# Attention loop written out, bank count carried through the groups, low halves moved between additions

## What was changed

`groups` calls `body` for all 32 groups with plain numbers, without a loop instruction. `bank` and `bank_free` count the blocks through all groups, so that block n always has bank n modulo 3 and waits for block n - 3. In the projection the loop over the batches on VectorE is written out, and the low half of a tile is taken while the tile just before it is added, between that tile's rows 2 and 3; before, it was taken after all four rows of the tile two places before it. The loops over batches on ScalarE and TensorE stay.

```diff
@@ -740,20 +740,13 @@
         full, summed = sem("projection_full"), sem("summed")
         block = ctx.enter_context(nc.Block())
 
-        def bank(k):
-
-            return 1 if k == PER_GROUP - 1 else k % 3
+        def bank(g, k):
+
+            return (PER_GROUP * g + k) % 3
 
         def bank_free(g, k):
 
-            before = {0: 4, 1: 2, 2: 4, PER_GROUP - 1: 2}.get(k, 3)
-            return lin(g, PER_GROUP, k - before + 1)
-
-        def scored(g, c):
-
-            if isinstance(g, int):
-                return PER_GROUP * g + c
-            return (g[0] * 2) * (g[1] * PER_GROUP // 2) + (g[2] * PER_GROUP + c)
+            return PER_GROUP * g + k - 2
 
         def slot(g, n):
             return g % n if isinstance(g, int) else g[2] % n
@@ -772,12 +765,7 @@
 
             body(-2, range(X_LATE, UNITS))
             body(-1, range(UNITS))
-            body(0, range(UNITS))
-            body(1, range(UNITS))
-            with eng.Fori(0, (GROUPS - 4) // 4) as m:
-                for o in range(2, 6):
-                    body((m, 4, o), range(UNITS))
-            for g in range(GROUPS - 2, GROUPS):
+            for g in range(GROUPS):
                 body(g, range(UNITS))
 
         def exists(g):
@@ -935,7 +923,7 @@
                         wait(act, added, lin(g, 2 * (POOLED - 1), (POOLED - 1) * q + max(j, 1)))
                     else:
                         wait(act, d_full, lin(g, 2, q + 1))
-                nc.scalar.activation(pr[:, w % 8, h, :], psS[:, bank(HG * w + h), :], ACT.Exp,
+                nc.scalar.activation(pr[:, w % 8, h, :], psS[:, bank(g, HG * w + h), :], ACT.Exp,
                                      scale=keep["scal"]["escale"]).then_inc(exp_done, 1)
 
             def high_tile(b, f):
@@ -982,7 +970,7 @@
                 h, t, kh = r // per_head, r % per_head // 2, r % 2
                 if r == 0:
                     wait(dve, nm_ready, lin(n, 1, -1))
-                nc.vector.tensor_reduce(mx[:, slot(n, 2), h, t, kh:kh + 1], psX[:, bank(r), :], axis=AX.X, op=ALU.max).then_inc(max_done, 1)
+                nc.vector.tensor_reduce(mx[:, slot(n, 2), h, t, kh:kh + 1], psX[:, bank(n, r), :], axis=AX.X, op=ALU.max).then_inc(max_done, 1)
 
             def negate(n):
                 dve.wait_ge(max_done, lin(n, PER_GROUP, PER_GROUP))
@@ -1020,9 +1008,9 @@
                 dve.wait_ge(ot_hi, lin(b, 2, f + 1))
                 nc.vector.tensor_tensor(otl[f], ot[f], oth[f], ALU.subtract).then_inc(ot_lo, 1)
 
-            def add_tile(b, f):
+            def add_tile(b, f, rows):
                 dve.wait_ge(y_loaded[f], lin(b, 16, 16))
-                for i in range(4):
+                for i in rows:
                     dve.wait_ge(full, lin(b, 8, 4 * f + i + 1))
                     nc.vector.scalar_tensor_tensor(y[f][:, i, :], ps[:, i, :], keep["scal"]["oscale"], y[f][:, i, :],
                                                    ALU.mult, ALU.add).then_inc(summed, 1)
@@ -1031,22 +1019,22 @@
             low_tile(0, 0)
             low_tile(0, 1)
             invert(GROUPS - 1, 1)
-            with dve.Fori(0, B - 1) as b:
+            for b in range(B):
                 for f in range(2):
-                    add_tile((b, 1, 0), f)
-                    low_tile((b, 1, 1), f)
-            for f in range(2):
-                add_tile(B - 1, f)
+                    add_tile(b, f, (0, 1, 2))
+                    if b + f > 0 and (b, f) != (B - 1, 1):
+                        low_tile(b + f, 1 - f)
+                    add_tile(b, f, (3,))
 
         @block.tensor
         def _(pe):
             def scores(g, w, h):
                 hf, i = divmod(w, KT_N)
-                wait(pe, exp_done, scored(g, bank_free(0, HG * w + h)))
+                wait(pe, exp_done, bank_free(g, HG * w + h))
                 if w == 0 and h == 0:
                     pe.wait_ge(aug_loaded, lin(g, 32, 32))
                     pe.wait_ge(ones_loaded[slot(g, 2)], turn(g, 16) + 16)
-                nc.tensor.matmul(psS[:, bank(HG * w + h), :], kT[0:AUG, slot(g, 4), h, i:L:KT_N],
+                nc.tensor.matmul(psS[:, bank(g, HG * w + h), :], kT[0:AUG, slot(g, 4), h, i:L:KT_N],
                                  qT[0:AUG, slot(g, 4), h, hf * BANK:(hf + 1) * BANK], start=True, stop=True).then_inc(s_full, 1)
 
             def outputs(g, w):
@@ -1067,7 +1055,7 @@
                 if r % per_head == 0:
                     pe.wait_ge(qk_loaded[slot(n, 2)][h], turn(n, 32) + 32)
                 wait(pe, max_done, bank_free(n, r))
-                nc.tensor.matmul(psX[:, bank(r), :], qT[0:STACK, slot(n, 4), h, t * P:(t + 1) * P],
+                nc.tensor.matmul(psX[:, bank(n, r), :], qT[0:STACK, slot(n, 4), h, t * P:(t + 1) * P],
                                  kT[0:STACK, slot(n, 4), h, kh * BANK:(kh + 1) * BANK], start=True, stop=True).then_inc(x_full, 1)
 
             def maxima_rows(g):
```

## The computation

```python
def attention(xn, W_qkv, W_o):               # Q, K, V: 16 heads x 1024 x 32 per batch
    qkv = einsum('bld,ed->ble', xn, W_qkv).reshape(b, 3, H, L, D_H)
    Q, K, V = qkv[:, 0], qkv[:, 1], qkv[:, 2]
    attn = softmax(einsum('bhqd,bhkd->bhqk', Q, K) * D_H ** -0.5, axis=-1)
    out = einsum('bhqk,bhkd->bhqd', attn, V).transpose(0, 2, 1, 3).reshape(b, L, D_IN)
    return einsum('bld,ed->ble', out, W_o)

def ffn(xn, w_fc, w_proj):                    # bitlinear: norm, ternary weights
    return bitlinear(gelu(bitlinear(xn, w_fc)), w_proj)

xn = layernorm(x)
result = x + attention(xn, W_qkv, W_o) + ffn(xn, w_fc, w_proj)
```

## The kernel as it stood

| what | value |
|---|---|
| time, median of 3 runs | 3477.92 us (3476.27 to 3479.62) |
| the profiled execution's own time | 3480.74 us |
| its span | 3478.8 us |
| mean granted TensorE clock | 0.978 of full speed |
| TensorE busy | 3328.9 us (96%) |
| VectorE busy | 2421.4 us (70%) |
| ScalarE busy | 1993.5 us (57%) |
| GpSimd busy | 1966.7 us (57%) |

### Its profile

One profiled execution on the slowest core, in us unless ns is written; L12 is line 12 of the kernel. 1 busy time (PEld: TensorE's weight loads), 2 busy tenths in 40 slices (PEclk: granted clock), 3 DMA queues, 4 the chain that ended last, 5 costly groups with the idle time before them and its releaser, 6 DMA issues.

```text
span 3478.8 us, 56956 instructions
## 1 busy us (share of the span) xinstructions
PE 3328.9 (96%) x17648; PEld 1369.2 (39%) x17648; DVE 2421.4 (70%) x3450; ACT 1993.5 (57%) x2949; POOL 1966.7 (57%) x690
## 2 busy tenths in 40 slices
PE   3899999999999999989999999999999999999798
PEld 2444444444444444432333333333333333333233
DVE  6676666666666666668777777777777777777134
ACT  3444444444444444425777777777777777777511
POOL 0322222323323233215999898989989899899600
PEclk7899999999999999987999999999999999999999
DMA  4122222222222222233333333433433332331277
GB/s 169 73 69 90 84 93 80 87 79 88 88 88 85 83 83 84 81 85 60 81 72 68 78 72 64 84 70 66 84 70 66 77 77 66 76 76 44 71 275 259
DMA packets 376034, 308.49 MB, mean 89 GB/s; under 512 B 300672, under 2 KB 317056, under 8 KB 365440
## 3 DMA queue, kind: packets, MB, share of 16 engines
q1 hardware_dynamic: 375744, 304.69, 32.6%
HBM read 96.99 MB, written 139.46 MB: 68 GB/s over the span
## 4 chain that ended last, share of the span: by engine, by line
PE 45%; DMA 3%; issue 2%; DVE 2%; POOL 1%; ACT 1%; SPq 0%; DVEq 0%; POOLq 0%; ACTq 0%
PE outputs L1061 14%; PE es_for_maxima_and_scores L1070 13%; PE es_for_maxima_and_scores L1049 12%; PE misc L1094 5%; DVE half_maxima L985 2%; DMA k_stackT<-attention_scratch 2%; DMA out<-q_stackT 1%; POOL probs_sum L906 1%; ACT probs L938 1%; PE es_for_maxima_and_scores L1127 1%; DVE q_stackT L1027 0%; ACT k_stackT L944 0%; DMA q_stackT<-stack_scratch 0%; PE misc L1078 0%; SPq L891 0%
## 5 line engine op out<-in xcount | busy, mean ns | idle before, releaser
L985 DVE TENSOR_REDUCE half_maxima<-es_for_maxima_and_scores 128x1 f32<-128x512 f32 x2048 | 1275.4, 681 | 368.4 <-PE es_for_maxima_and_scores L1070 368.2
L938 ACT ACTIVATE probs<-es_for_maxima_and_scores,scalars 128x512 f32<-128x512 f32 x2048 | 1256.8, 690 | 420.4 <-PE es_for_maxima_and_scores L1049 420.1
L906 POOL TENSOR_TENSOR probs_sum<-probs_sum,probs 128x2048 f32<-128x2048 f32 x256 | 1163.4, 4545 | 16.9
L1070 PE MATMUL es_for_maxima_and_scores<-k_stackT,q_stackT 96*128 96x512 f16 x2048 | 802.2, 393 | 21.7 <-DMA q_stackT<-stack_scratch 11.2
L1049 PE MATMUL es_for_maxima_and_scores<-q_stackT,k_stackT 98*128 98x512 f16 x2048 | 781.9, 384 | 27.5 <-issue 18.4
L1061 PE MATMUL outputs<-probs,v_rows 128*32 128x512 f32 x4096 | 544.9, 604 | 1.2 <-ACT probs L938 0.8
L402 POOL TENSOR_TENSOR gelu_sum<-gelu_sum,gelu_out 128x1024 f32<-128x1024 f32 x96 | 254.9, 2655 | 451.5 <-ACT gelu_out L577 451.5
L1070 PEld LDWEIGHTS es_for_maxima_and_scores<-k_stackT,q_stackT 96*128 96x128 f16 x2048 | 200.0, 98 | 622.5 <-DVE half_maxima L985 467.6
L906 POOL TENSOR_TENSOR probs_sum<-probs 128x2048 f32<-128x2048 f32 x64 | 291.4, 4553 | 210.4 <-ACT probs L938 210.4
L640 PE MATMUL psA<-x_hi,ternary_fcT 128*128 128x512 f16 x1024 | 389.9, 381 | 1.5 <-DVE x_lo L448 1.4
L1049 PEld LDWEIGHTS es_for_maxima_and_scores<-q_stackT,k_stackT 98*128 98x128 f16 x2048 | 295.2, 145 | 241.3 <-ACT probs L938 46.9
(11 more groups left out here) (126 smaller groups left out, 3172.0 us busy)
## 6 DMA issues: line engine op xcount, KB each, us to landing
stack_scratch<-hi_hi_lo_hi_rows SPq DMA_DIRECT2D x32, 1536.0 KB, 5.1
stack_scratch<-hi_hi_lo_hi_rows SPq DMA_DIRECT2D x32, 576.0 KB, 5.9
v_scratch<-v_rows_out SPq DMA_DIRECT2D x32, 576.0 KB, 6.9
x_rows<-in_L_attn_x SPq DMA_DIRECT2D x16, 1024.0 KB, 4.8
x_plus_ffn_scratch<-x_rows SPq DMA_DIRECT2D x16, 1024.0 KB, 3.9
v_rows<-v_scratch SPq DMA_DIRECT2D x32, 512.0 KB, 4.0
inverse_denominators<-denominators_scratch SPq DMA_DIRECT2D x256, 64.0 KB, 2.0
attention_scratch<-out_normed SPq DMA_DIRECT2D x64, 256.0 KB, 2.1
```

The lines of the kernel that those rows point to most:

```text
L906: nc.gpsimd.tensor_tensor(acc[:, hf], pr[:, 0] if j == 1 else acc[:, hf], pr[:, j], ALU.add).then_inc(added, 1)
L938: nc.scalar.activation(pr[:, w % 8, h, :], psS[:, bank(HG * w + h), :], ACT.Exp, scale=keep["scal"]["escale"]).then_inc(exp_done, 1)
L985: nc.vector.tensor_reduce(mx[:, slot(n, 2), h, t, kh:kh + 1], psX[:, bank(r), :], axis=AX.X, op=ALU.max).then_inc(max_done, 1)
L1070: nc.tensor.matmul(psX[:, bank(r), :], qT[0:STACK, slot(n, 4), h, t * P:(t + 1) * P], kT[0:STACK, slot(n, 4), h, kh * BANK:(kh + 1) * BANK ...
```

## Forecast, written ahead of the run

TensorE was taken to bound the attention loop, so each gap counts. Jumps minus 18 us, banks minus 16 us and projection minus 5 us sum to minus 39 us: 3439 us, 3408 to 3468 in 8 of 10 cases.

## On the chip

The kernel now needs 1.1% less time.

The changed kernel takes 3439.99 us (median of 4 runs, 3437.01 to 3441.16) against 3477.1 us for the kernel before (4 runs, 3474.3 to 3479.62): 37 us less, a ratio of 0.9892 with a 95% interval of 0.9879 to 0.9904.

What follows compares the result with a forecast made beforehand.

Steps and rivals of the forecast that it cites:

- The jumps: Attention loop: six jumps back leave TensorE idle about 3 us each, 18.4 us in all; straight code: minus 18 us.
- The banks: Attention loop: bank order restarting per group costs 15 us for maxima, 9 us for scores; three banks throughout: minus 16 us.
- the two gaps: Attention loop, per group: a wait at the maxima costing about 0.47 us, and a late start of scores costing 0.28 us.
- the discount of a third: Attention loop: only two thirds of the 24 us come back, since VectorE still has the group's negation to do there.
- The projection: Projection: of TensorE's 24.1 us idle, 16.6 us is for additions queued behind a low half; moving it: minus 5 us.
- The uncovered part: Projection: row 3's matmuls, 2.6 us, must cover 3.06 us of VectorE work; about half a microsecond stays per tile, 8 us.
- The other side: Attention loop: entering new code costs 3 us in each of 28 groups, adding 66 us, about 3523 us; slower: chance 0.07.

## Afterwards

### Why the prediction was right, and where it was not

The forecast was 3439 us, the measured time 3440 us. The mechanisms in the attention loop were right, both forecast too small (34 us, where the stage gained 43.9 us); the projection was forecast to gain 5 us and lost 6 to 8 us. That these errors nearly cancelled, and the number came so near, was luck.

**Main cause.** The gain is that of TensorE's gaps in the attention loop. TensorE bounds that stage (in the changed kernel it waits there for 0.5 us in all), so each gap taken away counts in full: from the first to the last of the 32 transposes of the maxima, one per group, the stage took 1625.0 us before and 1581.1 us after, 43.9 us less, while the whole kernel gained 37 us. With the loop written out alone the stage lost 21.0 us of this, with the banks counted on top another 22.9 us.

**The jumps**, forecast at 18 us from six idle times of 3 us. With the loop written out alone the kernel took 3455.5 us instead of 3478.0 us, 22.5 us less. The term was mis-sized because only idle time was counted. After five of the six pauses the granted clock was low, 0.57 on average over 4 us at the first, and matmuls started 0.43 us apart instead of 0.22 us. Such a jump cost a group 4.3 to 4.7 us, the one jump without the drop 2.8 us: 25.6 us together, of which the straight groups, 0.18 us longer each, took some 5 us back; why they are longer is open.

**The banks**, forecast at 16 us, as two thirds of 24 us of gaps. Bank numbers counted on through all groups, on top of straight code, brought 23.3 us (3432.2 against 3455.5 us), 0.79 us per group, where the two gaps read from the trace before made 0.47 and 0.28 us. The sizes were right; the discount of a third was wrong. It supposed that VectorE's negation would keep part of the gap, but with three banks throughout TensorE waited for VectorE once in the whole loop, 0.5 us.

**The projection**, forecast at 5 us less. Here a step failed. (A tile's high half is ScalarE's cast of it, its low half VectorE's subtraction; TensorE needs both, and works on a tile in four rows, each added by VectorE.) With the old order of additions and low halves put back into the changed kernel it took 3432.2 us: the moved low halves cost 7.8 us. The forecast weighed TensorE's 24.1 us of idle time there against half a microsecond per tile, 8 us over sixteen tiles, by which row 3's matmuls are too short to cover an addition and the low half; how 5 us come out of the two it does not say. Of the 24.1 us, 7.5 us were the projection's start, which the change does not touch, and another 5.4 us a single wait; what was left was some 0.9 us in each of twelve waits. And it took the queue on VectorE for the whole cause of the additions' waits.

What the term left out is a loop through the transfers: a tile's load, its cast to the high half, its low half, the additions behind it, the store and the load that waits for that store follow each other with hardly a gap, one turn in two tiles: 22.3 us in the old order, 23.35 us in the new one, while TensorE's matmuls need 10.36 us per tile. With one addition behind the low half instead of four, the store starts 2.0 us sooner, close behind a load, and then takes 9.3 us instead of 6.8 us, the load 8.6 instead of 8.1 us. A tile grows from 11.1 to 11.65 us, some 7.7 us over the projection. That the nearness of the load slows the store is read from these orders; no run moved a store alone. TensorE feels it as a late low half: it waited 25.8 us for low halves in the new order, and only the 7.5 us at the start in the old one, where a low half was ready a whole tile ahead. Taking the low half one row earlier did not help (3438.2 us), since a turn of the loop stayed at 23.5 us. Issuing the loads from another queue did not either (3440.2 us): the casts no longer waited for them, but stores took 10.3 us and additions waited for the stored sums. The uncovered part that the forecast did price exists, and was mis-sized: with the stores cut to a quarter in both orders the loop has room, the old order runs at 10.35 us per tile and the new one at 11.05 us, 0.7 us more and not half a microsecond.

**The other side.** A pause of 3 us at each group's entry into new code, forecast as the way to a slower kernel (66 us more), did not come: with straight code TensorE has no pause of that kind in the loop.

### What to carry to other kernels

Price a hardware loop's jump on the bounding engine from one turn of the loop to the next, by marks such as one instruction per turn, and not from the idle time alone: here slow matmuls behind the pause added half as much again. Where a ring of buffers restarts in each turn and the turn's length is not a multiple of the ring, the seam costs a wait per turn; a count carried through removes it. Before work is moved to save an engine's waits, follow the buffers behind it through stores and loads: here additions came out 2 us sooner, but the store that they released went out among loads and landed later, and the preparation that had been ready a whole tile ahead was now needed at once.

### What the hardware showed that was not expected

- A jump back left TensorE without an instruction for 2.8 to 3.3 us, and in each of the six pauses the queues that carry instructions moved one packet of 16 KB on q8 and two of 8 KB on q14. Those of the first pause (1906.4 to 1909.6 us; queue, kind: packets, MB, share of 16 engines):

```profile
q8 instruction: 1, 0.02, 2.5%
q14 instruction: 2, 0.02, 2.1%
```

  The 16 KB packet starts 0.06 to 0.42 us after the pause does, and the pause lasts 1.2 to 1.6 us beyond the end of the last of the three; what fills that rest is open, and the trace does not say for which engine a packet is. With the loop written out alone the pauses were gone, and the packets fell from 174 to 146 on q8 and from 116 to 67 on q14. The Trainium skill, page "Runtime: NRT & Kernel Launch", section "Instruction fetch mechanics", says that a taken branch out of the fetched window must wait for its target to be fetched; the packets in the pauses agree. Its page "Advanced Engine Details and Errata", section "Control Flow Timing", gives some 0.05 to 0.11 us for a branch; the pause here was more than twenty times that, and the measurement decides.
- In the projection a store of 1 MB took on average 6.8 us when it went out 3.9 us after a load's issue, 8.7 us at 2.5 us and 9.3 us at 1.9 us; the kernel's last store, with no other transfer beside it, took 4.3 us.
- Pauses of nearly equal length were followed by a lower clock in five cases and not in the sixth (2.96 us idle, granted clock 1.00 from 2543 to 2547 us). The shortest, 2.81 us, was followed by one: from 2331 to 2336 us, around its end, the granted clock was 0.73 on average.
